# Graph attention: edge sums from gathered rows replaced by edge counts of node pairs and dense products

## The diff under test

The rows of all nodes stay in SBUF as a high and a low float32r part; the HBM table and the indirect gathers of the edges go. There are 20 destination tiles of 125 nodes, each in five banks of 25. A source node is split into a high digit (20 values) and a low digit (128). For five chunks of edges of each bank, GpSimd makes one-hot rows of the low digit, VectorE one-hot columns of destination and high digit (500 wide), both bf16, and TensorE multiplies them: PSUM then has the number of edges of every pair of a source and a destination of the bank. ScalarE and VectorE make the weights of all pairs of a tile (20 x 125 elements a partition), VectorE multiplies them by the counts, sums them for the denominators and splits them into two float32r parts, and TensorE multiplies them by the resident rows in three products for each of 20 source tiles. The addition of x, the second normalisation and the logits of a tile run inside the loop, one tile behind. The experts' weights are loaded when the last tile's products are done. Work for banks with more than five chunks stands behind a branch.

```diff
+    TN = N // NT
+    NB = 5
+    BD = TN // NB
+    BW = BD * NT
+    SLOTS = 5
...
-                    nc.gpsimd.indirect_dma_start(
-                        out=rows[:, r, c, :], out_offset=None, in_=table,
-                        in_offset=bass.IndirectOffsetOnAxis(ap=idx[:, r, c:c + 1], axis=0)).then_inc(got[r], 16)
...
+            def digits_of(c, k, keys, los, ones, keys_done, los_done, at, ones_done):
+                nc.gpsimd.tensor_copy(los, lo_e[:, bass.ds(c, SLOTS)]).then_inc(los_done, 1)
+                nc.gpsimd.tensor_tensor(keys, kd[:, bass.ds(c, SLOTS)],
+                                        kbase[:, bass.ds(k, 1)].to_broadcast([P, SLOTS]), ALU.subtract).then_inc(keys_done, 1)
+                pool.wait_ge(los_done, at)
+                pool.sem_inc(lo_free, 1)
+                for j in range(SLOTS):
+                    m = nc.gpsimd.tensor_scalar(ones[:, j, :], lo_id[:, :], los[:, j:j + 1], None, ALU.is_equal)
+                m.then_inc(ones_done, 1)
...
+            def count(cnt, ones, cols):
+                for c in range(SLOTS):
+                    m = pe.matmul(cnt, ones[:, c, :], cols[:, c, :], start=(c == 0), stop=(c == SLOTS - 1))
...
+            def counts(t):
+                if not (isinstance(t, int) and t < 1):
+                    pe.wait_ge(S_ok, t)
+                for b in range(NB):
+                    pe.wait_ge(one_lo_ok, NB * t + b + 1)
+                    pe.wait_ge(one_d_ok, NB * t + b + 1)
+                    count(ps_cnt[:, b, :], one_lo[:, b, :, :], one_d[:, b % 3, :, :]).then_inc(cnt_ok, 1)
...
+            def neighbours(t, s, h0, h1):
+                three = [(S_hi, rows_hi), (S_lo, rows_hi), (S_hi, rows_lo)]
+                if h0 == 0:
+                    pe.wait_ge(S_lo_ok, t + 1)
+                    if not (isinstance(t, int) and t < 2):
+                        pe.wait_ge(x1_ok, t - 1)
+                for h in range(h0, h1):
+                    for k, (a, r) in enumerate(three):
+                        m = pe.matmul(ps_agg[s][0:TN, :], a[:, s, h, :], r[:, h, :],
+                                      start=(h == 0 and k == 0), stop=(h == NT - 1 and k == 2))
...
+            def dst_tile(i, s):
+                peeled = isinstance(i, int)
+                if not (peeled and i >= NT - 1):
+                    counts(i + 1)
+                neighbours(i, s, 0, NT // 2)
+                if not (peeled and i < 1):
+                    normal_T(i - 1, 1 - s)
+                neighbours(i, s, NT // 2, NT)
+                if not (peeled and i < 1):
+                    logits(i - 1)
+                pe.matmul(ps_den, dsum[:, s, :], one[:, :], start=True, stop=True).then_inc(agg_ok, 1)
...
+            def edge_sums(t, s, h0, h1):
+                if h0 == 0 and not (isinstance(t, int) and t < 2):
+                    act.wait_ge(S_lo_ok, t - 1)
+                for h in range(h0, h1):
+                    m = nc.scalar.activation(z[:, s, h, :], sdst_b[:, bass.ds(TN * t, TN)], ACT.Identity,
+                                             bias=s_all[:, 0, h:h + 1])
+                if h1 == NT:
+                    m.then_inc(sum_ok, 1)
...
+            def dst_tile(i, s):
+                peeled = isinstance(i, int)
+                after = not (peeled and i >= NT - 2)
+                if after:
+                    edge_sums(i + 2, s, 0, NT // 2)
+                if not (peeled and i < 1):
+                    rstd2_of(i - 1, 1 - s)
+                if after:
+                    edge_sums(i + 2, s, NT // 2, NT)
+                if not (peeled and i >= NT - 1):
+                    high_S(i + 1, 1 - s)
+                if after:
+                    edge_weights(i + 2, s)
+                if not (peeled and i < 1):
+                    xnT_of(i - 1)
...
+            def columns(cols, keys):
+                for c in range(SLOTS):
+                    m = nc.vector.tensor_scalar(cols[:, c, :], col_id[:, :], keys[:, c:c + 1], None, ALU.is_equal)
...
+            def bank_columns(t, b):
+                dve.wait_ge(key_ok, NB * t + b + 1)
+                if b >= 3:
+                    dve.wait_ge(cnt_ok, NB * t + b - 2)
+                columns(one_d[:, b % 3, :, :], key[:, b, :]).then_inc(one_d_ok, 1)
...
+            def leak(t, s):
+                dve.wait_ge(sum_ok, t + 1)
+                tile = pairs_of(z[:, s, :, :])
+                nc.vector.scalar_tensor_tensor(out=tile, in0=tile, scalar=SLOPE, in1=tile, op0=ALU.mult, op1=ALU.max)\
+                    .then_inc(leak_ok, 1)
+            def weigh(t, s):
+                dve.wait_ge(z_ok, t + 1)
+                for b in range(NB):
+                    dve.wait_ge(cnt_ok, NB * t + b + 1)
+                    part = z[:, s, :, b * BD:(b + 1) * BD]
+                    m = nc.vector.scalar_tensor_tensor(out=part, in0=part, scalar=FINITE,
+                                                       in1=ps_cnt[:, b, :].rearrange("p (d h) -> p h d", h=NT),
+                                                       op0=ALU.min, op1=ALU.mult)
+                m.then_inc(S_ok, 1)
+            def split(t, s):
+                dve.wait_ge(S_ok, t + 1)
+                nc.vector.tensor_reduce(dsum[:, s, :], z[:, s, :, :].rearrange("p h d -> p d h"), AX.X, ALU.add)
+                dve.wait_ge(S_hi_ok, t + 1)
+                nc.vector.tensor_tensor(pairs_of(S_lo[:, s, :, :]), pairs_of(z[:, s, :, :]), pairs_of(S_hi[:, s, :, :]).bitcast(F32),
+                                        ALU.subtract).then_inc(S_lo_ok, 1)
+            def x1_of(t, s):
+                dve.wait_ge(agg_ok, t + 1)
+                nc.vector.tensor_single_scalar(den_s[0:TN, s, 0:1], ps_den, 0.0, ALU.is_gt)
+                nc.vector.tensor_single_scalar(den_s[0:TN, s, 1:2], ps_den, TINY, ALU.max).then_inc(den_ok, 1)
+                if not (isinstance(t, int) and t < 1):
+                    logit_of(t - 1)
+                dve.wait_ge(den_ok, 2 * t + 1)
+                nc.vector.reciprocal(den_s[0:TN, s, 2:3], den_s[0:TN, s, 1:2]).then_inc(den_ok, 1)
+                dve.wait_ge(ld_x1[s], 8 * t + 16 - 8 * s)
+                nc.vector.scalar_tensor_tensor(out=xr[0:TN, s, :], in0=bw_b[0:TN, :], scalar=den_s[0:TN, s, 0:1],
+                                               in1=xr[0:TN, s, :], op0=ALU.mult, op1=ALU.add).then_inc(xb_ok, 1)
+                dve.wait_ge(den_ok, 2 * t + 2)
+                dve.wait_ge(xb_ok, t + 1)
+                nc.vector.scalar_tensor_tensor(out=xr[0:TN, s, :], in0=ps_agg[s][0:TN, :], scalar=den_s[0:TN, s, 2:3],
+                                               in1=xr[0:TN, s, :], op0=ALU.mult, op1=ALU.add).then_inc(x1_ok, 1)
...
+            def xn2_of(t, s):
+                dve.wait_ge(rstd2_ok, t + 1)
+                if not (isinstance(t, int) and t < 2):
+                    dve.wait_ge(st_xn[s], 8 * t - 8 * s)
+                    dve.wait_ge(xnT_ps, t - 1)
+                nc.vector.tensor_scalar(xn2[0:TN, s, :], xr[0:TN, s, :], mv[0:TN, s, 0, 0:1], rstd[0:TN, s, 0:1],
+                                        ALU.subtract, ALU.mult).then_inc(xn2_ok, 1)
+            def dst_tile(i, s):
+                peeled = isinstance(i, int)
+                old = not (peeled and i < 1)
+                new = not (peeled and i >= NT - 1)
+                if old:
+                    x1_of(i - 1, 1 - s)
+                if new:
+                    bank_columns(i + 1, 3)
+                if old:
+                    stats2_of(i - 1, 1 - s)
+                if new:
+                    bank_columns(i + 1, 4)
+                if old:
+                    aggr2_of(i - 1, 1 - s)
+                if new:
+                    more_columns(i + 1)
+                    weigh(i + 1, 1 - s)
+                if not (peeled and i >= NT - 2):
+                    leak(i + 2, s)
+                if old:
+                    xn2_of(i - 1, 1 - s)
+                if not (peeled and i >= NT - 2):
+                    for b in range(3):
+                        bank_columns(i + 2, b)
+                if new:
+                    split(i + 1, 1 - s)
+            dve.wait_ge(ld_late, 32)
+            for b in range(NB):
+                bank_columns(0, b)
+            more_columns(0)
+            leak(0, 0)
+            weigh(0, 0)
+            for b in range(3):
+                bank_columns(1, b)
+            split(0, 0)
+            leak(1, 1)
...
```

More of the change, by code:

```diff
@@ L134, in gnn_moe_kernel @@
[L134 to L142, removed]
+        rows_hi = sg("rows_hi", [P, NT, D], F32R, first)
+        rows_lo = sg("rows_lo", [P, NT, D], F32R, first)
@@ L145, in gnn_moe_kernel @@
+        kbase_i = sg("kbase_i", [P, NBANK], I32, first)
+        seen = sg("seen", [P, 2, NCH], F32, first)
+        win_c = sg("win_c", [P, 6], F32, first)
+        win_i = sg("win_i", [P, 2], I32, first)
+        win_r = sg("win_r", [1, 3, NBANK], F32, first)
+        first.close()
         top[0] = 0
@@ L219, in gnn_moe_kernel, with x_of, row_of, pairs_of @@
         ps_edge = ps_h[1]
```

(214 more changed lines are left out.)

656 lines of the change are left out of this document (250 added, 406 removed).

## The computation

```python
# x: 2500 x 512, src and dst: 40000 each, dst sorted; 8 experts, 512 -> 256 -> 512, top 2
h = layernorm(x) @ W + b_w
s_dst, s_src = h @ a[:512], h @ a[512:]
w = exp(leaky_relu(s_dst[dst] + s_src[src] + b_a, 0.2))
denom = segment_sum(w, dst, 2500)
x = x + segment_sum((w / denom[dst])[:, None] * h[src], dst, 2500)
xf = layernorm(x)
probs = softmax(xf @ Wg + bg)
out = x + sum over the two best e of probs[:, e] * (gelu(xf @ W1[e] + b1[e]) @ W2[e] + b2[e])
```

## The kernel as it stood

| what | value |
|---|---|
| median of 3 runs | 853.75 us (852.58 to 855.87) |
| profiled execution, its own time | 858.28 us |
| its span in the trace | 856.6 us, 14847 instructions |
| busy | PE 677.6 us, POOL 501.5, DVE 430.7, ACT 398.2 |
| chain that ended last, by engine | POOL 37%, PE 19%, issue 19%, DMA 9%, DVE 9% |
| software DMA queue | 107.63 MB, 51.8% of 16 engines |
| HBM traffic | 118.97 MB read, 33.47 MB written |

### Its profile

One profiled execution on the slowest core, in us unless ns is written; L12 is line 12 of the kernel. 1 busy time (PEld: TensorE's weight loads), 2 busy tenths in 40 slices (PEclk: granted clock), 3 DMA queues, 4 the chain that ended last, 5 costly groups with the idle time before them and its releaser, 6 DMA issues.

```text
span 856.6 us, 14847 instructions
## 1 busy us (share of the span) xinstructions
PE 677.6 (79%) x3136; PEld 524.6 (61%) x3137; DVE 430.7 (50%) x1126; ACT 398.2 (46%) x1085; POOL 501.5 (59%) x610
## 2 busy tenths in 40 slices
PE   3989458889888888988888888587338999999960
PEld 2767346667666766776767676454136776777640
DVE  5999335555555555555555555682692222222220
ACT  4333255555555555555555555175203444554430
POOL 5000377778888888788788875101024677787750
PEclk9999879999999999999999999887659999999995
DMA  5342477776776767777776676099903677677768
GB/s 199 99 148 94 126 201 194 198 197 188 187 190 190 188 188 194 199 195 189 192 188 189 189 200 175 27 317 360 378 4 89 118 125 145 122 132 129 130 76 251
DMA packets 58539, 147.74 MB, mean 172 GB/s; under 512 B 8917, under 2 KB 18757, under 8 KB 58121
## 3 DMA queue, kind: packets, MB, share of 16 engines
q0 software_dynamic: 35456, 107.63, 51.8%
q1 hardware_dynamic: 22968, 37.16, 12.5%
q10 hardware_dynamic: 80, 2.56, 0.9%
HBM read 118.97 MB, written 33.47 MB: 178 GB/s over the span
## 4 chain that ended last, share of the span: by engine, by line
POOL 37%; PE 19%; issue 19%; DMA 9%; DVE 9%; POOLq 2%; ACT 2%; SPq 1%; DVEq 0%; ACTq 0%
POOL rows L488 32%; DMA result<-y,si 5%; PE ps L808 5%; PE ps L644 4%; PE ps L818 4%; PE ps L690 3%; POOL idx L477 2%; DMA xn_table<-xn 1%; DMA rows<-node_table,idx 1%; PE ps L800 1%; DMA x_all<-in_x_dram 1%; PE ps L740 1%; DVE junk L1072 1%; ACT E L890 1%; DVE rows L1068 1%
## 5 line engine op out<-in xcount | busy, mean ns | idle before, releaser
L690 PE MATMUL ps<-rows,S 128*128 128x257 f32 x1568 | 367.3, 393 | 84.5 <-DVE S L1153 84.5
L690 PEld LDWEIGHTS ps<-rows,S 128*128 128x128 f32 x1568 | 303.1, 196 | 148.6 <-DVE S L1153 103.6
L488 POOL DMA_INDIRECT rows<-node_table,idx x316 | 325.0, 1028 | 85.6 <-issue 75.0
L890 ACT ACTIVATE E<-sdst_b,rows 128x128 f32 x784 | 237.6, 387 | 201.2 <-DMA rows<-node_table,idx 201.2
L1147 DVE SCALAR_TENSOR_TENSOR Wt<-E 128x512 f32<-128x512 f32 x98 | 68.3, 697 | 206.3 <-ACT E L890 206.0
L1153 DVE SCALAR_TENSOR_TENSOR S<-node_id,dstT,Wt 128x128 f32<-128x128 f32 x392 | 111.2, 345 | 4.7 <-DVE Wt L1147 4.7
L808 PE MATMUL ps<-W_e,xgT 128*128 x352 | 84.5, 383 | 0.0
L818 PE MATMUL ps<-W_e,hidT 128*128 x176 | 82.8, 593 | 0.6 <-ACT hidT L988 0.6
L587 POOL DMA_INDIRECT result<-y,si x44 | 70.7, 1606 | 17.5 <-POOL gi L535 10.7
L1160 DVE TENSOR_TENSOR acc<-acc,ps 128x514 f32 x99 | 67.5, 682 | 7.1 <-PE ps L690 6.5
L477 POOL COPY idx<-srcT 128x4 int32 (+1 forms) x79 | 22.3, 283 | 83.2 <-DMA node_table<-rows 82.7
(11 more groups left out here) (192 smaller groups left out, 501.7 us busy)
## 6 DMA issues: line engine op xcount, KB each, us to landing
W_e<-in_L_ffn_W_dram SPq DMA_DIRECT2D x16, 512.0 KB, 6.2
node_table<-rows SPq DMA_DIRECT2D x20, 258.0 KB, 2.7
result<-acc SPq DMA_DIRECT2D x20, 256.0 KB, 5.0
xn_table<-xn SPq DMA_DIRECT2D x20, 256.0 KB, 5.2
rows<-node_table,idx POOLq DMA_INDIRECT x316, 3.8
x_all<-in_x_dram SPq DMA_DIRECT2D x19, 256.0 KB, 3.3
out_dram<-result SPq DMA_DIRECT2D x1, 2500.0 KB, 16.7
out_dram<-result ACTq DMA_DIRECT2D x1, 2500.0 KB, 18.2
```

The costliest lines, as they stand in the source:

```text
L488: nc.gpsimd.indirect_dma_start(out=rows[:, r, c, :], out_offset=None, in_=table, in_offset=bass.IndirectOffsetOnAxis(ap=idx[:, r, c:c + 1] ...
L690: m = pe.matmul(ps_agg[q][:, a, 0:HALF], S[:, w, c, :], rows[:, r, c, a * HALF:(a + 1) * HALF], start=(c == 0), stop=(c == GC - 1))
L890: m = nc.scalar.activation(e[:, q, c, :], sdst_b[:, bass.ds(tile * P, P)], ACT.Exp, bias=bias, scale=scale)
```

## Forecast, written ahead of the run

VectorE was to bound the edge loop: 122 + 19 x 25.1 + 23 for the last tile and its logits = 622 us against 604, so 853.75 + 18 = 872 us, range 822 to 925.

## Measured

The kernel now needs 6.7% more time.

The changed kernel takes 912.53 us (median, 910.79 to 914.78) against 855.06 us for the kernel before on the same chip: a ratio of 1.067, 95% interval 1.0647 to 1.0693. It is slower, as forecast, but by 57 us and not by 18.

What follows compares the result with a forecast made beforehand.

Steps and rivals of the forecast that it cites:

- VectorE becomes the bound: Edge loop: VectorE needs 24 us a step, about 25.1 with handovers, against 21 us for TensorE.
- Leak, sum and subtraction over 2500 elements cost 2.75 each: VectorE's three long passes in a tile step: 2.75 us each, 8.2 us together.
- the strided sum of 320: Denominator sum: at the strided reduction's 0.77 us for 320 elements, over 2 us more a step, kernel above 910 us.
- weighing: VectorE in a tile step: five weighings of 500 elements take 3.4 us.
- the additions, statistics, scale and small steps: VectorE's second normalisation in a tile step: two adds, statistics, scale and small steps take 4.4 us.
- the comparisons: VectorE in a tile step: 25 comparisons of 500 elements take 7.5 to 8 us.
- the wait: Handovers between VectorE, ScalarE and TensorE inside a step: they lengthen it from 24 to about 25.1 us.
- About 25 us after 97: First tile: its counts, sums, weights and split come before the loop's steps and end at 122 us.
- GpSimd's digit work hides: Edge loop: GpSimd's digit work hides while VectorE is the bound; no time was given for it.
- The forecast's fast case: Comparisons under 0.3 us and handovers fully hidden: step 22.7 us, stage ends at 576, kernel 826 us.
- routing, experts and the later loading of the weights: After the edge stage: routing and experts stay as they are, the weights' loading hidden under routing.

## Review

### Why the prediction was right in direction and wrong in size

**The main cause.** The kernel became slower because VectorE's own work for a tile of 125 nodes fills the loop (445 of 480 us busy, 26.14 us a step), and the part that is too long is the sum of the edge weights for the denominators, which reads its 2500 elements at steps of 125 floats: 5.0 us against 2.75 for other passes over as many. With this sum reading in order and nothing else changed, it took 2.75 us and the kernel 866.3 us in place of 912.5. So taking away this one access pattern gives back 46 of the 57 us lost. (Leaving out four fifths of GpSimd's digits, or the logarithm's table loads, gave back 28 us each; such gains do not add up, as told below.)

**That VectorE becomes the bound: right.** The forecast took TensorE at 21 us and VectorE at 24 us a step, 25.1 with handovers. In the changed kernel's trace VectorE runs from one pass into the next with a single longer wait, 1.64 us, in the step shown, and VectorE has the largest share of the chain that ended last, 38%. That the kernel became slower did not hang on the mis-sized term below: with the sum in order it still took 1.0105 of the kernel before (1.0032 to 1.0178).

**"Leak, sum and subtraction over 2500 elements cost 2.75 each": the term that was mis-sized.** Leak and subtraction measured 2.77 and 2.75 us, the sum 5.01. The warning stood in the trace of the kernel before: a sum of 320 strided elements took 769 ns there, and one of 320 in order 486:

```profile
L1336 DVE TENSOR_REDUCE per<-choice 128x8 f32<-128x320 f32 x1 | 0.5, 486 | 0.0
```

An estimate from these two, 283 ns more for 320 elements, gives 2.2 us more for 2500, and 2.26 were measured. The forecast named the strided sum of 320 as a risk, with a time above 910 us, and kept the cheap figure in its sum. The Trainium skill, page "SBUF — State Buffer", section "Door 1: The DMA port swizzle", says that accesses which leave a 16-byte line each time pay a penalty. The trace agrees for the sum, whose elements lie 500 bytes apart: 5.01 us, against 2.75 in order.

**The other terms of the step came out smaller together.** In the step shown, counted from the start of one pass to the start of the next, leak, sum and subtraction took 10.3 us (forecast 8.2), weighing 3.0 (3.4), the additions, statistics, scale and small steps 3.4 (4.4), the comparisons 7.8 (7.5 to 8) and the wait 1.64 (1.1). So the step was only 1.0 us longer than forecast, 19 x 1.0 = 20 us of the 40 us by which the time was missed.

**"About 25 us after 97" for the first tile: wrong by 18 us.** The first tile's subtraction ended at 139.9 us, not at 122. VectorE finished the node rows at 107 us, 10 later than assumed; in its queue stand the rows' low parts and, for about 4 us between 94 and 102 us, the search for each bank's first chunk. That these are the whole of the delay was not tested. After that GpSimd's 3.5 us for a bank of digits held the comparisons back by 4.9 us; with one fifth of the digits this tile was 5.6 us earlier.

**"GpSimd's digit work hides": wrong.** The forecast worked out no sum for GpSimd; in the changed kernel's loop GpSimd was busy 392 of 480 us. With one fifth of the digits and nothing else changed the kernel took 884.5 us, 28 us less than 912.5. The two engines delay each other: VectorE's comparison of 500 columns takes 389 ns beside the full digit work and 349 beside a fifth of it, and, with the sum in order, GpSimd's five digit tiles take 2.92 us beside the weighing and 5.66 where the leak, a VectorE pass of 2.77 us over 2500 elements, falls among them. The Trainium skill, page "SBUF — State Buffer", section "Who interferes with whom", says that a VectorE instruction with two inputs in SBUF contends with a GpSimd instruction that reads SBUF. The leak is such a pass, and the 2.74 us by which GpSimd's group grew, about the length of the leak, agree.

**Where the gains stop.** The bounds lie close behind each other. With the sum in order GpSimd sets the step (23.9 us; it is busy 393 of 410 us). With the sum in order and one fifth of the digits the kernel took 843.9 us, 1.4% less than the kernel before (0.9863), at 22.8 us a step; there the addition of x, the last two banks' columns, the counts and the 60 products of the next tile form a ring of VectorE and TensorE, and TensorE alone is busy 381 of 410 us (21.2 us a step, as forecast). Taking the logarithm's table loads out gave 28 us in the changed kernel (884.6) and nothing beside the other two edits (844.0). The forecast's fast case, 22.7 us a step and 826 us, nearly had the step of that kernel, but not its late start. And that the kernel with the sum in order, 866.3 us, comes near the 872 us forecast is luck in part: its first tile was 16.5 us later than the forecast's and its 19 steps 1.2 us shorter each, and these largely cancel.

**What was right by the trace.** Everything behind the router's logits takes 254 us in the changed span (from 657.9 to 911.5) and 252 before (from 604 to 856.6), so routing, experts and the later loading of the weights cost next to nothing more than before, as forecast.

### What to carry to other kernels

Price a pass by the row that has its access pattern, not only its length: a strided reduction cost 1.8 times one in order here, and as one of many terms it carried four fifths of the loss. When work moves from gathers to dense passes, write down every engine's sum for a step and the ring of handovers as well; here VectorE set the step at 26.1 us, GpSimd's digits the next at 23.9 and the ring the one after at 22.8, so one edit gave 46 us and three together only 69. These edits show where the time goes and are no repairs: what it costs to lay the weights out so that the true denominators can be summed in order was not measured. Check that helper work on GpSimd really hides beside VectorE, since each can lengthen the other's instructions.

### What the runs showed of the hardware that was not expected

- A shorter wait can cost time: with the sum in order, taking out ScalarE's table loads made the kernel slower, 874.6 us against 866.3, and this vanished with four fifths of GpSimd's digits taken out (844.0 and 843.9). Which VectorE passes then meet which digits was not followed further.
- Reading PSUM at steps of 20 floats cost VectorE nothing that shows: the weighing's 500 elements took 670 ns, and a pass over 512 elements of PSUM in order 692 in the kernel before. Reading SBUF at steps of 125 floats cost 5.01 us against 2.75.
- ScalarE loads a table before each logarithm and again before each exponential that follows it, 1283 ns each, 40 loads over the 20 tiles. The Trainium skill, page "ScalarE: Activation LUTs", section "What ACT_TABLE_LOAD costs", gives about 1283 ns for the load itself, and the trace agrees.
